# Delta rule: two buffers for the diagonal blocks, GpSimd's base case moved to the head of its step, and the next heads' weights loaded in small parts

## The diff under test

The blocks get two buffers, used by the chunk's parity. SyncE's order in a step becomes: inverted blocks out, inverse in, matrix out, next blocks in. The load of the next blocks waits for the blocks' stores of one step earlier instead of this step's; the wait moves from the start of the base case to its end. GpSimd runs the first half of the base case ahead of the squares and the second half right after them; only the unit diagonal and the transposed copy (`base_out`) stay at the end of its step. The next pair's weights are loaded over chunks 0 to 6 instead of in chunks 1 and 4.

```diff
-        Db = sb("Db", [P // BLK * U, BLK, BLK])
+        Db = sb("Db", [P // BLK * U, 2, BLK, BLK])
...
-                def blocks_from_memory(s):
+                def blocks_from_memory(s, c):
                     sp.wait_ge(am_out.sem, am_out.after(s))
                     settled()
-                    sp.wait_ge(x_out.sem, x_out.after(s))
-                    sp.dma_start(Db[:], blocks(A_am)).then_inc(am_in.sem, 16)
+                    sp.wait_ge(x_out.sem, x_out.before(s))
+                    sp.dma_start(Db[:, (c + 1) % 2], blocks(A_am)).then_inc(am_in.sem, 16)
...
+                def next_weights(q, par, c, s):
+                    if c < 5:
+                        sp.wait_ge(convolved.sem, convolved.after(s - 3))
+                        settled()
+                        for i in ((0, 1), (2,), (3,), (4,), (5,))[c]:
+                            load_piece(sp, q + 1, 1 - par, i)
+                    elif c == 5:
+                        sp.wait_ge(gate_projected.sem, gate_projected.after(s - 3))
+                        settled()
+                        load_gate(sp, q + 1, 1 - par)
+                    elif c == 6:
+                        sp.wait_ge(out_ready.sem, out_ready.after(s - 3))
+                        settled()
+                        load_out(sp, q + 1, 1 - par)
...
                         s = q * NC + c
+                        inverse_to_memory(s, c)
+                        inverse_from_memory(s, c)
                         if more or c < NC - 1:
                             am_to_memory(s, c)
-                        inverse_to_memory(s)
-                        inverse_from_memory(s, c)
-                        if more or c < NC - 1:
-                            blocks_from_memory(s)
-                        if more and c == 1:
-                            sp.wait_ge(convolved.sem, convolved.after(s - 3))
-                            settled()
-                            for i in range(6):
-                                load_piece(sp, q + 1, 1 - par, i)
-                        if more and c == 4:
...
+                            blocks_from_memory(s, c)
+                        if more:
+                            next_weights(q, par, c, s)
...
                     if first == 1:
                         pool.wait_ge(am_in.sem, am_in.before(s))
-                        pool.wait_ge(x_out.sem, x_out.before(s))
...
-                def base_out(s):
+                def base_out(s, c):
+                    D = Db[:, c % 2]
                     pool.wait_ge(base_steps.sem, base_steps.after(s))
+                    pool.wait_ge(x_out.sem, x_out.before(s))
...
                             stage_front(s)
+                            base_case(s, c, 1, BLK // 2)
                             squares(s, c)
-                            base_case(s, 1, BLK // 2)
+                            base_case(s, c, BLK // 2, BLK - 1)
                             norms(s)
                             keep_rq(s, c)
                             out_factors(s, c)
                             weights(s, c)
-                            base_case(s, BLK // 2, BLK - 1)
-                            base_out(s)
+                            base_out(s, c)
                             unit_diagonal(s, c)
```

More of the change, by code:

```diff
@@ L668, in am_to_memory, with inverse_to_memory @@
                     sp.dma_start(whole(A_am), AM[:, ring(c, 1), :, 0, :]).then_inc(am_out.sem, 16)
-                def blocks_from_memory(s):
+                def blocks_from_memory(s, c):
                     sp.wait_ge(am_out.sem, am_out.after(s))
                     settled()
-                    sp.wait_ge(x_out.sem, x_out.after(s))
-                    sp.dma_start(Db[:], blocks(A_am)).then_inc(am_in.sem, 16)
-                def inverse_to_memory(s):
+                    sp.wait_ge(x_out.sem, x_out.before(s))
+                    sp.dma_start(Db[:, (c + 1) % 2], blocks(A_am)).then_inc(am_in.sem, 16)
+                def inverse_to_memory(s, c):
                     sp.wait_ge(base_done.sem, base_done.step(s, 1))
@@ L679, in inverse_to_memory @@
                     sp.wait_ge(x_in.sem, x_in.before(s))
-                    sp.dma_start(blocks(A_x), Db[:]).then_inc(x_out.sem, 16)
+                    sp.dma_start(blocks(A_x), Db[:, c % 2]).then_inc(x_out.sem, 16)
                     sp.wait_ge(base_done.sem, base_done.after(s))
@@ L695, in pair_of_heads @@
                         s = q * NC + c
+                        inverse_to_memory(s, c)
+                        inverse_from_memory(s, c)
                         if more or c < NC - 1:
                             am_to_memory(s, c)
-                        inverse_to_memory(s)
-                        inverse_from_memory(s, c)
-                        if more or c < NC - 1:
-                            blocks_from_memory(s)
-                        if more and c == 1:
-                            sp.wait_ge(convolved.sem, convolved.after(s - 3))
-                            settled()
-                            for i in range(6):
-                                load_piece(sp, q + 1, 1 - par, i)
-                        if more and c == 4:
[L708 to L713, removed]
+                            blocks_from_memory(s, c)
+                        if more:
+                            next_weights(q, par, c, s)
                 am_to_memory(-1, -1)
-                blocks_from_memory(-1)
+                blocks_from_memory(-1, -1)
                 with rounds(sp, HP // 2 - 1) as qq:
@@ L750, in squares, with base_case @@
                     nc.gpsimd.tensor_tensor(Qsq[:], QK[:, ring(c, 1), 1], QK[:, ring(c, 1), 1], ALU.mult).then_inc(q_squared.sem, 1)
-                def base_case(s, first, last):
+                def base_case(s, c, first, last):
+                    D = Db[:, c % 2]
                     if first == 1:
                         pool.wait_ge(am_in.sem, am_in.before(s))
-                        pool.wait_ge(x_out.sem, x_out.before(s))
                     for k in range(first, last):
@@ L761, in base_case @@
                             pool.wait_ge(base_steps.sem, base_steps.step(s, 2 * (k - 1)))
-                        nc.gpsimd.tensor_tensor(prod, Db[:, 0:k, k:k + 1].broadcast_to([P // BLK * U, k, n]),
-                                                Db[:, k:k + 1, k + 1:].broadcast_to([P // BLK * U, k, n]),
+                        nc.gpsimd.tensor_tensor(prod, D[:, 0:k, k:k + 1].broadcast_to([P // BLK * U, k, n]),
+                                                D[:, k:k + 1, k + 1:].broadcast_to([P // BLK * U, k, n]),
                                                 ALU.mult).then_inc(base_steps.sem, 1)
                         pool.wait_ge(base_steps.sem, base_steps.step(s, 2 * k - 1))
-                        nc.gpsimd.tensor_tensor(Db[:, 0:k, k + 1:], Db[:, 0:k, k + 1:], prod, ALU.add).then_inc(base_steps.sem, 1)
-                def base_out(s):
+                        nc.gpsimd.tensor_tensor(D[:, 0:k, k + 1:], D[:, 0:k, k + 1:], prod, ALU.add).then_inc(base_steps.sem, 1)
+                def base_out(s, c):
+                    D = Db[:, c % 2]
                     pool.wait_ge(base_steps.sem, base_steps.after(s))
+                    pool.wait_ge(x_out.sem, x_out.before(s))
                     settled()
-                    nc.gpsimd.memset(Db[:].rearrange("p i j -> p (i j)")[:, 0:BLK * BLK:BLK + 1], 1.0).then_inc(base_done.sem, 1)
+                    nc.gpsimd.memset(D.rearrange("p i j -> p (i j)")[:, 0:BLK * BLK:BLK + 1], 1.0).then_inc(base_done.sem, 1)
                     pool.wait_ge(base_done.sem, base_done.step(s, 1))
                     settled()
-                    nc.gpsimd.tensor_copy(Dt[:], Db[:].rearrange("p i j -> p j i")).then_inc(base_done.sem, 1)
+                    nc.gpsimd.tensor_copy(Dt[:], D.rearrange("p i j -> p j i")).then_inc(base_done.sem, 1)
                 def unit_diagonal(s, c):
```

## The computation

```python
def _L0_attn_ref(hidden_states, W_qkv, W_ab, conv_w, A_log, dt_bias, o_norm_w, W_o):
    qkv = hidden_states @ W_qkv
    a, bb, gate = jnp.split(hidden_states @ W_ab, [HV, 2 * HV], axis=-1)
    qkv = jax.nn.silu(_causal_depthwise_conv(qkv, conv_w))      # 4 taps
    q, k, v = jnp.split(qkv, [KEY_DIM, 2 * KEY_DIM], axis=-1)
    ...
    beta = jax.nn.sigmoid(bb) * 2.0
    g = -jnp.exp(A_log) * jax.nn.softplus(a + dt_bias)
    q = _l2norm(q) * DK ** (-0.5)
    k = _l2norm(k)
    # per token: S = S*exp(g); delta = (v - k.S)*beta; S = S + k (x) delta; o = q.S
    o = _gated_delta_rule(q, k, v, g, beta)
    o = o * jax.nn.silu(gate)
    o = o * jax.lax.rsqrt(jnp.mean(o * o, axis=-1, keepdims=True) + EPS) * o_norm_w
    return o.reshape(b, t, VAL_DIM) @ W_o
```

## Baseline

| | |
|---|---|
| time, median of 3 runs (lowest to highest) | 2750.77 us (2748.88 to 2757.2) |
| the profiled execution: its time, its span | 2762.57 us, 2760.7 us |
| busy over the span: PE, DVE, ACT, POOL | 91%, 63%, 53%, 38% |
| PE busy in 200 us of the delta rule (400 to 600) | 193.41 us, granted clock 1.00 of full speed |
| GpSimd busy in the same 200 us | 124.89 us |
| from 400 to 1320 (40 steps): GpSimd waits for ScalarE's QK before Qsq | 159.1 us, 40 times |
| the same stretch: GpSimd waits for the blocks (Db) by DMA | 53.2 us, 39 times, at most 3.4 |
| the same stretch: TensorE (L1244, turned outputs) waits for ScalarE's Zf | 16.1 us, 17 times, at most 1.9 |

### Its profile

The page is one execution under the profiler, slowest core; times in us unless marked ns, Lnnn a source line. Parts: engine busy times, 40 slices in busy tenths (PEclk is TensorE's granted clock), DMA queues, the critical chain, the costliest instruction groups (busy, mean ns, idle before and its releaser), DMA issues. The chain is left out here.

```text
span 2760.7 us, 67058 instructions
## 1 busy us (share of the span) xinstructions
PE 2515.2 (91%) x21859; PEld 1791.6 (65%) x21859; DVE 1726.3 (63%) x4084; ACT 1468.3 (53%) x4198; POOL 1042.5 (38%) x3038
## 2 busy tenths in 40 slices
PE   5999999999999999999999859995888886999998
PEld 4787878888888788888788725552333333565554
DVE  5676777777777677777777535544677765454442
ACT  2677777777777777777777511110555551111111
POOL 3466666666666566666666411101000000010000
PEclk9999999999999999999999979996899998999999
DMA  2121211211212112112111030001133214232322
GB/s 72 33 53 44 52 48 42 54 48 45 54 43 52 48 41 52 48 47 52 43 41 41 24 115 1 1 0 30 33 56 54 47 28 113 44 46 29 57 44 40
DMA packets 296076, 125.39 MB, mean 45 GB/s; under 512 B 121168, under 2 KB 290640, under 8 KB 295728
## 3 DMA queue, kind: packets, MB, share of 16 engines
q1 hardware_dynamic: 295728, 121.05, 20.3%
HBM read 80.29 MB, written 23.72 MB: 38 GB/s over the span
## 5 line engine op out<-in xcount | busy, mean ns | idle before, releaser
L1016 DVE SCALAR_TENSOR_TENSOR dr_conv<-PS,dr_cw,dr_conv 128x256 f32<-128x256 f32 x1185 | 571.6, 483 | 94.0 <-ACT dr_conv L860 63.0
L1154 PE MATMUL PS<-Xc,dr_Wp 128*128 128x262 f32 x1584 | 446.9, 405 | 10.8 <-PEq L645 6.4
L1154 PEld LDWEIGHTS PS<-Xc,dr_Wp 128*128 128x128 f32 x1584 | 273.8, 193 | 49.1 <-issue 10.4
L762 POOL TENSOR_TENSOR dr_Dm<-dr_Db 32x14 f32<-32x14 f32 (+6 forms) x896 | 231.5, 258 | 139.0 <-DMA dr_Db<-dr_am 78.9
L766 POOL TENSOR_TENSOR dr_Db<-dr_Db,dr_Dm 32x14 f32<-32x14 f32 (+6 forms) x896 | 237.4, 265 | 71.0 <-POOL dr_Dm L762 0.3
L192 POOL TENSOR_TENSOR n_rstd<-n_rstd,half 128x4 f32<-128x4 f32 x16 | 16.9, 1056 | 647.1 <-DVE n_rstd L148 647.1
L860 ACT ACTIVATE dr_conv<-PS,dr_cw 128x256 f32<-128x256 f32 x395 | 189.3, 479 | 127.8 <-PE PS L1154 127.7
L2010 ACT ACTIVATE at_PT<-PS 128x512 f32<-128x512 f32 (+3 forms) x384 | 170.5, 490 | 123.7 <-PE PS L1927 101.5
L2029 DVE TENSOR_REDUCE at_mx<-PS 128x1 f32<-128x128 f32 (+7 forms) x256 | 181.1, 752 | 85.7 <-PE PS L1900 84.0
L2277 PE MATMUL PS<-XT,ex_W 128*128 128x512 f32 x512 | 230.8, 593 | 0.0
L2335 ACT ACTIVATE do_sg<-PS 128x512 f32<-128x512 f32 x80 | 47.8, 597 | 318.3 <-PE PS L2277 318.3
(11 more groups left out here) (263 smaller groups left out, 5756.3 us busy)
## 6 DMA issues: line engine op xcount, KB each, us to landing
dr_am<-dr_AM SPq DMA_DIRECT2D x64, 256.0 KB, 2.3
dr_Tm<-dr_t SPq DMA_DIRECT2D x64, 256.0 KB, 2.9
dr_Xm<-dr_x SPq DMA_DIRECT2D x64, 256.0 KB, 3.4
do_cwB<-do_cw_rows SPq DMA_DIRECT2D x64, 256.0 KB, 8.5
dr_Wp<-in_L_W_qkv SPq DMA_DIRECT2D x96, 64.0 KB, 1.9
at_qs<-at_QP SPq DMA_DIRECT2D x96, 64.0 KB
at_ks<-at_QP SPq DMA_DIRECT2D x96, 64.0 KB
ex_W<-in_w SPq DMA_DIRECT2D x16, 256.0 KB, 5.4
```

Source lines behind the costliest of these rows:

```text
L762: nc.gpsimd.tensor_tensor(prod, Db[:, 0:k, k:k + 1].broadcast_to([P // BLK * U, k, n]), Db[:, k:k + 1, k + 1:].broadcast_to([P // BLK * U, ...
L1016: ins = nc.vector.scalar_tensor_tensor(out, src[:, :, j:j + P], cw[:, w, hh, kind, j:j + 1], out, ALU.mult, ALU.add)
L1154: last = nc.tensor.matmul(bank[i % 2][:, 0:B * CW].rearrange("p (b n) -> p b n", b=B), Wp[:, w, k, kind, hh, :], Xc[:, (c + 2) % NC, k, :, ...
```

## Expected

TensorE was taken to bound the kernel, a GpSimd and DMA loop close behind; after the change that loop would reach 25.5 us a step, an excess of 2.4 us over 64 steps, 150 us, giving 2900 us, range 2815 to 2965.

## On the chip

Change in run time: +6.4%.

The changed kernel is slower: 2930.36 us median (2925.27 to 2937.5, 4 runs) against 2753.98 us (4 runs), a ratio of 1.0643 with a 95% interval of 1.0612 to 1.0675. That is 176 us, or 2.76 us for each of the 64 steps.

What follows compares the result with a forecast made beforehand.

Steps and rivals of the forecast that it cites:

- a loop through GpSimd and the transfers close behind: Loop through GpSimd and the DMA queue before the change: 22.0 of 23.1 us, fitting barely behind TensorE's 22.82 busy.
- the second buffer of the blocks frees nothing: Blocks' load: it still follows the inverse in SyncE's order, so the second buffer was forecast to free nothing.
- the matrix's trip adds 2.3 us and 0.4 of issue: Decay matrix to memory, now behind the inverse's landing: 2.3 us trip plus 0.4 issue enter the loop, hidden before.
- queueing 0.6: Decay matrix in the DMA queue behind two loads of 256 KB: about 0.6 us more.
- the blocks' landing gains 1.2 us: Landing of the next blocks: may lose some 1.2 us, since no large load is in front of it.
- GpSimd's squares of q enter the loop with 1.0 us: GpSimd's squares, now between the base case's halves: they enter the loop, 1.04 us by the rows, 1.0 in the sum.
- late landings of the inverse: Late landings, swallowed by the slack of before, now all count in the loop: 0.4 us a step.
- The sum: Loop per step after the change: 22.0 + 2.7 + 1.0 - 1.2 = 24.5, with queueing 0.6 and late landings 0.4, 25.5 us.
- GpSimd's factors then come late: GpSimd's factors after the change: they come late and TensorE waits at the turned outputs; no separate size given.
- spreading the weights' loads gives nothing: Next pair's weight loads: spreading them gives nothing, as SyncE has idle time in each step.
- The way to the other side: Unloaded transfer times, GpSimd using 4 us idle, loop below TensorE's 22.8, rare waits gone: 2728 us; faster 0.09.

## Afterwards

### Why the prediction was right, and where its sum was off

**The main cause.** SyncE issues all transfers from one queue, in order, and the change puts the matrix behind the stores and loads of the inverse. The trip of the matrix to memory, hidden before under the second half of the base case, thereby enters the loop that runs from the blocks through GpSimd's base case, the inverse to memory, the matrix and back to the next blocks. With this swap of SyncE's order alone in the kernel before, the time went from 2756.2 to 2905.1 us, 84% of the loss of the whole change; and with matrix and blocks ahead of the inverse in the changed kernel, nothing else touched, it went from 2930.4 back to 2786.6 us. GpSimd's new order (first half of the base case, squares, second half, then the norms) is a second cause, smaller in this combination: with its old order back the changed kernel took 2911.0 us.

**That TensorE bounds the kernel before, with a loop through GpSimd and the transfers close behind: right in the main.** The mean step was 22.94 us before. After it was 25.62, TensorE was busy 91% of it, and GpSimd waited 517.4 us for blocks where it had waited 78.9. But the loop was closer than the prediction's 22.0 us: before the change TensorE was busy 97% of the time from 400 to 1320 us, and GpSimd's base case waited for blocks in 39 of 40 steps. With matrix and blocks ahead of the inverse and GpSimd's old order the mean step is 22.38 us, so some 0.56 us a step of the kernel before went to the loop, as far as these runs show.

**That the second buffer of the blocks frees nothing, as their load still follows the inverse: right.** With SyncE's new order and GpSimd's old one the kernel took 2911.0 us with two buffers and small weight loads, 2905.1 with one buffer and the old loads. With the blocks ahead of the inverse and GpSimd's old order, it took 2727.7 us, 0.9% under the kernel before.

**That the matrix's trip adds 2.3 us and 0.4 of issue, and queueing 0.6: right in kind, too small.** The prediction gave it 3.3 us in all, the 0.6 as an estimate without a row. From the matrix's issue to the blocks' issue it is 3.61 us on average in the changed kernel, where it starts right behind two loads of 256 KB, and 4.73 in one step (849.35 to 854.08). With nothing ahead of it, in the kernel that sends matrix and blocks before the inverse, the same stretch is 2.40 us. So trip and issue cost 2.4 instead of 2.7, and the queueing 1.2 instead of 0.6.

**That the blocks' landing gains 1.2 us, as no large load stands ahead of it: right.** Its median went from 3.1 to 1.9 us.

**That GpSimd's squares of q enter the loop with 1.0 us: right in the row, not in the effect.** In the changed kernel they stand in the loop with 0.99 us, but putting GpSimd's order back gained only some 20 us, 0.3 a step. From the last store of the inverse to the first load the changed kernel took 2.12 us on average, and 2.68 with GpSimd's old order put back. And ahead of the norms GpSimd waited for VectorE's sums for 3.5 us in all from 400 to 1320 us, against 12.2 with the old order put back. The changed order so gave back some 0.8 of the 1.0.

**That late landings of the inverse, hidden before, add 0.4 us: half of it.** The sum took 1.95 us for this landing, from one step (910.22 to 912.17); the mean in the changed kernel is 2.12, some 0.2 more. The kernel before had a mean of 2.65, and late landings became rarer (11 of the 64 took over 2.2 us, 34 before). Why was not tested.

**That GpSimd's factors then come late and TensorE waits at the turned (transposed) outputs: right.** From 400 to 1320 us ScalarE waited 47.7 us in 27 times for GpSimd's factors ahead of Zf, against 13.2 in 15 before, and TensorE 51.8 us in 27 times for Zf, against 16.1 in 17.

**That spreading the weights' loads gives nothing: right.** With the loads in chunks 1 and 4 again the changed kernel took 2935.5 us.

**The way to the other side,** that GpSimd would use its idle time ahead of ScalarE's result and the loop end below TensorE's 22.8 us: the idle time was not saved but moved. The 159.1 us of waiting for QK became 296.0 us of waiting for blocks in the same stretch.

**The sum.** Predicted was a step of 25.5 us, measured was 25.62. What was off was the step of before: the prediction took the 23.10 us of a window for it, and the spacing of the stores gives 22.94. So the excess was put at 2.4 us a step where it was 2.7, and the time at 2900 where 2930 was measured, inside the range of 2815 to 2965. The near agreement of the step owes something to luck. The sum started from 22.0 us, read from one step with a short landing of the inverse (1.95 us, where the mean before was 2.65), and added 3.5; the mean step went up from 22.94 us by 2.7. The matrix's trip was 0.3 short, and the squares and the late landings together, put at 1.4, about 1 too large.

**The clock.** The prediction didn't speak of it. The granted clock fell from 1.00 to 0.94 between 400 and 1320 us and TensorE's busy time rose by 77 us in all (2515.2 to 2592.4). This is no visible part of the 176: GpSimd and SyncE set the step, and in those 36 steps GpSimd waited 296.0 us for blocks and 5.6 for VectorE and ScalarE together. No run had the clock alone changed.

**What stays open.** The parts don't add up. Under the old order of SyncE, GpSimd's new order, with the second buffer and the small loads, costs more than the whole change: with only SyncE's order undone the changed kernel took 2989.6 us, since VectorE's matrix now waits for norms that stand behind the base case, and SyncE kept the finished blocks back until it was sent. Moving the load of the next blocks ahead of the inverse in that kernel, and nothing else, brought it to 2786.6 us. Under the new order of SyncE the same GpSimd order costs about 20 us, and with the blocks sent ahead 59. No run had GpSimd's new order alone with one buffer, so how much of the 2989.6 is that order's by itself is not measured. Nor is it separated what holds the 2786.6 us above the 2751.2 of the kernel before: its profiled step was 22.97 us on average, against 22.94.

### What to carry to other kernels

A second buffer frees nothing while one in-order queue puts its load behind the transfers that the buffer was to uncouple: follow the queue's order once around, from an arrival to the next, and add up the loop. A transfer that was hidden costs its full trip, here 3.6 us in a step of 23, once it is placed behind another's landing; 1.2 us of it came back, as the small load behind it no longer queued. And moving an engine's early idle time to work that others wait for less puts its later products back: norms behind a whole base case made the matrix late, which a different order of transfers turned into 59 us more.

### What the runs showed of the hardware

- A store of 256 KB issued right behind two loads of that size took 3.3 us (median, changed kernel) to land instead of 2.3 (kernel before); a load of 32 KB took 3.1 us right behind them (before) and 1.9 without (changed kernel).
- TensorE's granted clock moved with waits of about 2 us in most steps: from 400 to 1320 us it was 1.00 in the kernel before, 0.94 in the changed one, 0.92 in the changed kernel with the matrix sent first. The same four multiplications took 1.15 and 1.95 us on the two sides of one wait of 2.22 us; the clock read 0.50 from 949 to 952 us and 1.00 again from 953.
- The time from the issue of the inverse's last store, 32 KB, to the issue of the first load that waits for it was 1.86 to 1.97 us in 30 of the 64 steps of the kernel before, and up to 4.11 in the others (819.11 to 823.22), with no other transfer of SyncE in between. In the 23.10 us that followed, TensorE was busy for 21.71 us instead of 22.8; behind one of 3.81 us (at 1072.9) for 21.38. What makes a landing late was not tested.
